# The last three steps of an attention loop and the first two batches of cross attention in one written-out order

**Profiler page.** The page is one execution under the profiler, slowest core; times in us unless marked ns, Lnnn a source line. Parts: engine busy times, 40 slices in busy tenths (PEclk is TensorE's granted clock), DMA queues, the critical chain, the costliest instruction groups (busy, mean ns, idle before and its releaser), DMA issues.

```text
span 893.0 us, 15397 instructions
## 1 busy us (share of the span) xinstructions
PE 836.5 (94%) x4956; PEld 685.7 (77%) x4956; DVE 652.5 (73%) x1276; ACT 524.5 (59%) x1386; POOL 557.4 (62%) x557
## 2 busy tenths in 40 slices
PE   4699999999999999999999999999999976799887
PEld 3688888888888888888888888888878842456555
DVE  7646877678777877686878687867787768777743
ACT  2656566666565656575656566656665524765663
POOL 0456676767675867685858676676776715555451
PEclk9999999999999999999999999999999999999999
DMA  7501011001100110111010101110000000000000
GB/s 248 151 26 48 19 46 45 25 24 36 37 25 24 36 37 25 37 36 36 13 48 24 36 13 48 42 29 27 25 24 25 1 1 1 1 13 13 12 25 36
DMA packets 26783, 31.68 MB, mean 35 GB/s; under 512 B 2624, under 2 KB 15168, under 8 KB 26704
## 3 DMA queue, kind: packets, MB, share of 16 engines
q1 hardware_dynamic: 26704, 30.70, 11.2%
HBM read 28.59 MB, written 2.10 MB: 34 GB/s over the span
## 4 chain that ended last, share of the span: by engine, by line
PE 83%; DVE 6%; ACT 4%; issue 4%; POOL 2%; DMA 1%; SPq 0%; ACTq 0%; DVEq 0%; POOLq 0%
PE bank L570 6%; PE bank L568 6%; PE bank L635 6%; PE bank L569 6%; PE bank L636 6%; PE bank L610 6%; PE bank L625 6%; PE bank L598 6%; PE bank L529 4%; PE bank L531 3%; PE bank L530 3%; PE bank L579 3%; PE bank L587 3%; PE bank L619 3%; PE bank L686 2%
## 5 line engine op out<-in xcount | busy, mean ns | idle before, releaser
L1716 POOL TENSOR_TENSOR qr<-qs,cst 128x512 f32<-128x512 f32 x64 | 83.1, 1298 | 150.1 <-ACT qs L1021 150.1
L568 PE MATMUL bank<-wq_hi,hT_hi 128*128 128x512 f32 x256 | 109.6, 428 | 0.0
L1021 ACT ACTIVATE qs<-bank 128x512 f32<-128x512 f32 x64 | 38.3, 598 | 120.7 <-PE bank L570 120.7
L1029 ACT ACTIVATE eq<-qs,qmx 128x128 f32<-128x128 f32 x256 | 99.7, 398 | 14.0 <-DVE qmx L1391 14.0
L635 PE MATMUL bank<-wo_hi,oF 128*128 128x512 f32 x256 | 104.9, 410 | 0.7 <-ACT oF L1054 0.7
L570 PE MATMUL bank<-wq_hi,hT_lo 128*128 128x512 f32 x256 | 101.0, 394 | 0.0
L636 PE MATMUL bank<-wo_lo,oF 128*128 128x512 f32 x256 | 100.8, 394 | 0.0
L569 PE MATMUL bank<-wq_lo,hT_hi 128*128 128x512 f32 x256 | 99.9, 390 | 0.0
L1391 DVE TENSOR_REDUCE qmx<-qs 128x4 f32<-128x512 f32 x64 | 43.8, 684 | 74.9 <-ACT qs L1021 74.9
L529 PE MATMUL bank<-wkv_hi,hT_hi 128*128 128x256 f32 x256 | 87.2, 341 | 8.2 <-ACT v L970 3.5
L1709 POOL TENSOR_TENSOR qswap<-qs,cst 128x256 f32<-128x256 f32 x128 | 91.7, 738 | 0.0
(11 more groups left out here) (212 smaller groups left out, 2353.4 us busy)
## 6 DMA issues: line engine op xcount, KB each, us to landing
raw<-in_Wq SPq DMA_DIRECT2D x32, 256.0 KB, 2.8
raw<-in_Wo SPq DMA_DIRECT2D x32, 256.0 KB, 2.6
xs<-in_x SPq DMA_DIRECT2D x8, 256.0 KB, 4.4
raw<-in_Wk SPq DMA_DIRECT2D x16, 128.0 KB, 2.3
raw<-in_Wv SPq DMA_DIRECT2D x16, 128.0 KB, 2.7
ctx_sb<-in_ctxT SPq DMA_DIRECT2D x4, 512.0 KB, 6.9
out_x<-fin SPq DMA_DIRECT2D x8, 256.0 KB, 2.0
raw<-in_AT SPq DMA_DIRECT2D x4, 256.0 KB, 2.5
```

What stands on the lines that cost most here:

```text
L568: pe.matmul(Qp[:, :], hi[c], wq_hi[k % 2][:, c, :], start=(c == 0), stop=False)
L1029: op = act.activation(eq[:, g, :], qs[:, g, :], ACT.Exp, bias=qmx[:, g:g + 1], accum_out=qsm[:, g:g + 1])
```

**Old kernel.**

| | before |
|---|---|
| runs, us | 898.81, 894.57, 897.99; median 897.99 |
| profiled execution, its own time, us | 894.83 |
| its span, us | 893.0 |
| busy in the span: TensorE, VectorE, GpSimd, ScalarE | 94%, 73%, 62%, 59% |

**Reference program.**

```python
def reference(x, ctx_4096, ...):
    x = x + _L0_attn_ref(_layernorm(x, axis=-1), L0_attn_Wq, L0_attn_Wk, L0_attn_Wv, L0_attn_Wo)
    x = x + _L0_xattn_ref(_layernorm(x, axis=-1), ctx_4096, ctx_4096, ...)
    x = x + _L0_ffn_ref(_layernorm(x, axis=-1), ...)
    return x

def _L0_attn_ref(hidden_states, Wq, Wk, Wv, Wo):
    ...
    o_lin = gla_scan(softmax(q), softmax(k), v, log_sigmoid(k) / 16)
    y = sliding_window_attn(rope(q), rope(k), v)
    o_ = (0.5 * y + 0.5 * o_lin).astype(jnp.bfloat16).astype(jnp.float32)
    return o_.transpose(0, 2, 1, 3).reshape(b, n, H * D) @ Wo

def _L0_xattn_ref(query, key, value, ...):
    q = Wq @ query + bq
    k = (Wk @ key + bk) @ proj_k
    v = (Wv @ value + bv) @ proj_v
    prob = softmax(einsum('bdhn,bdhk->bhnk', q, k) / HD ** 0.5)
    x = einsum('bhnk,bdhk->bdhn', prob, v)
    return Wm @ x + bm

def _L0_ffn_ref(x, A_w, B_w, Wq_w, keys):
    scores = (x @ Wq_w.T) @ keys.T
    gate = softmax over the 16 highest of 64 scores, 0 elsewhere
    return ((x @ A_w.T) * gate per rank-8 group) @ B_w.T * 2
```

**Change tried.** The loop over n stops at N - 1 on four engines, and the loop over s starts at 2. What stood in the drain steps and in s = 0 and 1 is written out once for each engine, in a new order that mixes the two parts. `rsqrt2(0)` and `newton(0)` move to earlier places in step N - 1; the masks `own_keys(0)` and `own_values(0)` move into the steps N - 3 and N - 2 on GpSimd. The rounding of the last weights (`hi(u)` of `units_at(N)`) moves from s = 0 to just before s = 2 on ScalarE, and the four `split_up` from s = 1 to s = 2 on GpSimd. No operation is added, taken away or changed in size.

```diff
-        for n in range(-1, N + 3):
+        for n in range(-1, N):
...
-        for s in range(B):
+        transpose_q(N - 1)
+        transpose_qe(N - 1)
+        transpose_p(N - 2)
+        scores(N - 1)
+        query(0)
+        mix(N - 2)
+        xscores(0, 0)
+        project_o(N - 3)
+        xscores(0, 1)
+        linear_scores(N - 1)
+        transpose_p(N - 1)
+        query(1)
+        xscores(0, 2)
+        mix(N - 1)
+        project_o(N - 2)
+        xtranspose(0)
+        xscores(0, 3)
+        vtranspose(0)
+        xtranspose(1)
+        xscores(1, 0)
+        project_o(N - 1)
+        xtranspose(2)
+        query(2)
+        xscores(1, 1)
+        xtranspose(3)
+        xscores(1, 2)
+        vtranspose(1)
+        xmix(0)
+        xtranspose(4)
+        xscores(1, 3)
+        xout(0)
+        xtranspose(5)
+
+        for s in range(2, B):
...
+            if n == N - 1:
+                rsqrt2(0)
...
+        copy_qrT(N - 1)
+        copy_query(0)
+        exp_s(N - 1)
+        copy_o(N - 2)
+        widen(N - 2)
+        xexp(0)
+        xexp(1)
+        copy_query(1)
+        copy_o(N - 1)
+        widen(N - 1)
+        copy_xt(0, 0)
+        xexp(2)
+        copy_vT(0)
+        copy_xt(0, 1)
+        xexp(3)
+        copy_xt(0, 2)
+        xexp(4)
+        copy_query(2)
+        copy_xt(0, 3)
+        xexp(5)
+        rsqrt2(1)
+        copy_vT(1)
+        copy_mix(0)
+        copy_xt(1, 0)
+        xexp(6)
+        copy_xt(1, 1)
+        xexp(7)
+        for u in units_at(N):
+            hi(u)
+
+        for s in range(2, B):
...
                 softmax_s(n - 1)
+                if n == N - 1:
+                    newton(0)
                 sum_s(n - 1)
...
+        normalise2(0)
+        decay_q(N - 1)
+        join(N - 2)
+        softmax_s(N - 1)
+        normalise2(1)
+        sum_s(N - 1)
+        xmax(0)
+        residual(N - 3)
+        xmax(1)
+        causal(N - 1)
+        join(N - 1)
+        xsum(0)
+        xmax(2)
+        moments(B - 3)
+        xsum(1)
+        residual(N - 2)
+        normalise2(2)
+        xmax(3)
+        xsum(2)
+        moments(B - 2)
+        xmax(4)
+        xsum(3)
+        residual(N - 1)
+        moments(B - 1)
+        variance(1)
+        xmax(5)
+        xsum(4)
+        normalise2(3)
+        xmax(6)
+        xsum(5)
+        newton(1)
+        xmax(7)
+        xsum(6)
+        second_residual(0)
+        stats3(0)
+
+        for s in range(2, B):
...
+            if n == N - 3:
+                pool.wait_ge(w_ps, N - B)
+                pool.wait_ge(hms_ok, 1)
+                pool.wait_ge(kvx_ok, 2)
+                own_keys(0)
+            if n == N - 2:
+                own_values(0)
...
+        normalise_p(N - 1)
+        xnorm(0)
+        own_keys(1)
+        xnorm(1)
+        own_values(1)
+        xnorm(2)
+        xnorm(3)
+        xnorm(4)
+        own_keys(2)
+        xnorm(5)
+        own_values(2)
+        xnorm(6)
+
+        for s in range(2, B):
...
-            if s == 1:
+            if s == 2:
                 split_up(0)
...
```

More of the change, by code:

```diff
@@ L723, in _ @@
                 transpose_p(n - 2)
-            if n == N + 1:
-                xscores(0, 0)
             if w in (1, 2) and m_kv is not None:
@@ L741, in _ @@
                 mix(n - 2)
[L742 to L746, removed]
             if n == 1:
@@ L858, in end_up @@
             low_parts(f_of[b], zgT_hi_of[b], zgT_lo_of[b], 1).then_inc(f_ps, 1)
-        for s in range(B):
+        transpose_q(N - 1)
[31 more added lines that the diff above has]
+        for s in range(2, B):
             fa, fb = s - 2, s - 3
-            if s:
-                xscores(s, 0)
-                xtranspose(NT * s - 2)
+            xscores(s, 0)
+            xtranspose(NT * s - 2)
             if fb >= 0:
                 end_down(fb)
-            if 1 <= s < END:
+            if s < END:
                 query(s + 1)
[L870 to L874, removed]
+            xscores(s, 1)
+            xtranspose(NT * s - 1)
+            tokens(fa)
             if fb >= 0:
@@ L877, in _ @@
             vtranspose(s)
-            if s:
-                xmix(s - 1)
+            xmix(s - 1)
             xscores(s, 2)
             xtranspose(NT * s)
[L883 to L886, removed]
+            router_scores(fa)
+            xout(s - 1)
             if fb >= 0:
@@ L893, in _ @@
                 end_up(fb)
-            if fa >= 0:
-                begin_down(fa)
+            begin_down(fa)
         xtranspose(NT * B - 2)
@@ L1124, in _ @@
                 act.activation(cp[:, :, :, :], Wp[:, :].rearrange("p (b a k) -> p a b k", b=B, a=2), ACT.Copy).then_inc(cp_ok, 1)
-            if n == N:
-                copy_query(0)
             if steps(n, 2):
                 copy_o(n - 2)
-            if n == N + 1:
-                xexp(0)
             if n == 1:
@@ L1160, in _ @@
                 copy_kv(m_kv, w - 1)
[L1161 to L1167, removed]
         def normalise3(b):
@@ L1247, in copy_f @@
             act.activation(fs[:, :], f_of[b][:, :], ACT.Copy, scale=SCALING).then_inc(fs_ok, 1)
-        for s in range(B):
+        copy_qrT(N - 1)
[28 more added lines that the diff above has]
+        for s in range(2, B):
             fa, fb, fc = s - 2, s - 3, s - 4
-            if s:
-                copy_xt(s - 1, 2)
+            copy_xt(s - 1, 2)
             if fc >= 0:
                 copy_f(fc)
[L1255 to L1258, removed]
+            normalise3(fa)
+            xexp(NT * s)
             if fb >= 0:
                 copy_z(fb)
-            if 1 <= s < END:
+            if s < END:
                 copy_query(s + 1)
[L1264 to L1267, removed]
+            copy_xt(s - 1, 3)
+            copy_h3T(fa)
             if fb >= 0:
                 copy_zT(fb)
-            if s:
-                xexp(NT * s + 1)
+            xexp(NT * s + 1)
             copy_vT(s)
-            if s:
-                copy_mix(s - 1)
+            copy_mix(s - 1)
             copy_xt(s, 0)
-            if fa >= 0:
-                copy_router_scores(fa)
+            copy_router_scores(fa)
             xexp(NT * s + 2)
             copy_xt(s, 1)
-            if fa >= 0:
-                exp_router(fa)
+            exp_router(fa)
             xexp(NT * s + 3)
-            if s == 0:
-                for u in units_at(N):
-                    hi(u)
         copy_xt(END, 2)
@@ L1534, in _ @@
                 max_q(n)
-            if n == N:
-                normalise2(0)
             if steps(n, 1):
                 decay_q(n - 1)
-            if n == N + 2:
-                xmax(1)
             if steps(n, 2):
@@ L1544, in _ @@
                 residual(n - 3)
-            if n == N + 1:
-                xmax(0)
             if steps(n, 0):
@@ L1577, in _ @@
                 variance(0)
[L1578 to L1582, removed]
         def xsum(t):
@@ L1662, in _ @@
                 choose_gate(fb)
[L1663 to L1668, removed]
+            xmax(NT * s)
+            xsum(NT * s - 1)
+            xmax(NT * s + 1)
             xsum(NT * s)
-            if s == 0:
-                newton(1)
             if s + 2 < B:
@@ L1678, in _ @@
             xsum(NT * s + 1)
-            if fa >= 0:
-                choose_mark(fa)
+            choose_mark(fa)
             xmax(NT * s + 3)
             xsum(NT * s + 2)
-            if s:
-                second_residual(s - 1)
-                stats3(s - 1)
+            second_residual(s - 1)
+            stats3(s - 1)
         choose_gate(END - 2)
@@ L1756, in normalise_k, with own_values @@
             pool.tensor_tensor(ek[:, :, :], ek[:, :, :], spread(krz[:, :], D), ALU.mult).then_inc(knorm_ok, 1)
+        def own_values(b):
+            if b:
+                pool.wait_ge(vbT_ps, b)
+            pool.tensor_tensor(vbd[:, :, :], kvx[:, 1, b, :].unsqueeze(1).broadcast_to([P, XG, XK]),
+                               spread(gmask, XK), ALU.mult).then_inc(vbd_ok, 1)
         def own_keys(b):
@@ L1790, in _ @@
                 normalise_p(n - 1)
[L1791 to L1795, removed]
             if w == 2:
@@ L1842, in finish @@
             pool.tensor_tensor(fin[:, b % 2, :], fs[:, :], xs[:, b, :], ALU.add).then_inc(fin_ok, 1)
-        own_values(0)
-        for s in range(B):
+        normalise_p(N - 1)
[11 more added lines that the diff above has]
+        for s in range(2, B):
             fa, fb, fc = s - 2, s - 3, s - 4
-            if s:
-                xnorm(NT * s - 1)
+            xnorm(NT * s - 1)
             if fb >= 0:
                 gated(fb)
-            if s == 1:
+            if s == 2:
                 split_up(0)
@@ L1856, in _ @@
                 finish(fc)
-            if fa >= 0:
-                lo_h3T(fa)
-            if s == 1:
+            lo_h3T(fa)
+            if s == 2:
                 split_up(1)
```

**After the run.** New time over old: 0.9885, so faster.

The changed kernel takes 888.70 us (median of five runs, 884.26 to 889.25) against 897.99 us before: ratio 0.9885, 95% interval 0.9857 to 0.9913, 9 to 10 us faster. The profiled execution has a span of 882.5 us against 893.0 us, 10.5 us less.

The account below looks back on a forecast made before the run. The prediction took VectorE's order-caused waits between attention and cross attention's third batch, 9.48 us, to bound the gain: 897.99 - 9.5 + 1.5, about 890 us, with 885.5 to 895.5 us holding it 8 times in 10.

Parts of the forecast that it names:

- the step that the forecast of 890 us rested on: Between attention loop's end and cross attention's third batch, mixed queues keep VectorE nearly always busy; third batch starts 9 to 10 us earlier.
- VectorE's waits as the bound of the gain: VectorE's five largest idle times before the third batch, 1.61, 3.79, 1.27, 1.05 and 1.76 us, together 9.48 us, bound the gain.
- VectorE as the limit afterwards: In the rewritten stretch up to the third batch, walking the new queues with old durations leaves VectorE nearly always busy.
- The small moves: Small Newton steps and key and value masks pulled into the attention loop, where GpSimd idles; no separate size given.
- 1.5 us for moved work and new stalls: Work moved into or ahead of the third batch mostly finds idle time; with new small stalls, 1.5 us on the path.
- an early item that stalls a whole queue: In-order queue stalls early: only 3 us of gaps filled, 6.2 us added, about 901 us; no chance of its own.

**Why the prediction was right, and which term was off.**

The kernel became 9 to 10 us faster because VectorE, which has the most work in the stretch where attention ends and cross attention begins, no longer waits there: in the profiled executions it had 10.32 us of listed waits and has none, with 33.67 and 33.96 us of work, and the stretch, from the first transposition of the attention loop's last step to the first maximum of the third batch (tile 8), is 9.81 us shorter. That these waits would go was the step that the forecast of 890 us rested on, and 888.7 us lies in its range. That the size came out so close is in part luck: about 1.6 us of the waits that the forecast counted came from a low clock of TensorE, which another trace of the same order does not show there, as the point on the clock below tells.

- **VectorE's waits as the bound of the gain.** The forecast added the five largest waits to 9.48 us and called that a bound. All waits of the stretch were 10.32 us, two small ones of 0.59 and 0.25 us among them that it left out, and all went, so the stretch gained more than the bound. That these waits were mostly waits of an order and not a lack of work is shown by putting attention's items first again on TensorE, ScalarE and VectorE in the changed kernel: 12.53 us of waits, 899.69 us, nothing left of the gain.
- **VectorE as the limit afterwards.** Five extra reductions of together 3 us, at the same item of VectorE's queue, moved tile 8's maximum by 2.54 us after the change. In the kernel before they moved it by -0.13 us; there they lay in a wait, and passed its end by 0.7 us, which a faster clock of TensorE in that trace hid.
- **The small moves.** The forecast named the earlier Newton steps and masks beside the order, without a price. Alone, in the kernel before, they left the time where it was (ratio 1.0015, 0.9994 to 1.0035). With the new order but without them the kernel took 893.75 us. So the order by itself is worth about half, and the other half needs both: the first cross-attention scores can stand early in TensorE's queue only if their mask is there; without it TensorE waited 3.84 us at them, with the output projection behind them.
- **The term that was mis-sized: 1.5 us for moved work and new stalls.** The four roundings on ScalarE (2.17 us) and the four splits on GpSimd went to or just ahead of the third batch, and the forecast put 1.5 us on the path. With that work moved forward again the third batch took 15.53 us instead of 15.99 us, and the kernel 888.37 us, the same time within its interval. So the term was half a microsecond at most in the batch, and nothing that the time shows. The chain that ended last does pass through the rounding for 2.17 us; a share of the chain is not yet a gain. Without the 1.5 us the sum would have been 888.5 us.
- **The rival of the forecast, an early item that stalls a whole queue** (901 us), did not come, but it is real: with the masks late the kernel lost 5 us.
- **The clock is a part of the gain, not its main cause.** TensorE's granted clock was 0.92 of full speed in the stretch before and 1.00 after. In the kernel before, the output projection behind VectorE's largest wait, 3.79 us, ran at the lower clock; in the same kernel with five extra reductions on VectorE the clock was 1.00 there, and the projection was done 1.59 us sooner. So about 1.6 us of that wait, and by estimate of the 9.81 us, are the clock's. At most, by estimate, it is some 3.6 us, the 0.08 of 45.26 us that the granted clock lacked in the stretch before. The rest is the order's: with the rounding and the splits moved forward the clock fell once, for about 4 us, in the stretch of the changed kernel too (twice in the stretch before), and tile 4's maximum still came 22.74 us after the common start, against 32.02 us before. What share the clock has in the medians is open, since only one execution of each kernel was traced.

**What to carry to other kernels.**

Where one phase drains and the next fills, find the engine with the most work in that stretch and add up its listed waits; here that sum, 10.32 us, was close to what a better order brought, 9.81 us, when the items of both phases were mixed in each queue. Look at TensorE's granted clock beside each wait, as part of a wait can be a slow matmul and not the order: here about 1.6 us. An item put early in a queue must have all its inputs early, on engines far from the limit too: 1.4 us of masks on GpSimd decided over about 5 us, some 4 us of it directly. Test a supposed limit by adding work to it at the same item of both versions; 2.54 of 3 us after, and at most 0.7 us before, says more than the busy shares. Check that the clock is the same in the traces that are compared.

**What the runs showed of the hardware.**

Two small VectorE instructions were stretched to the end of a GpSimd instruction that ran beside them. The first product of the early Newton step, 4 columns wide, took 0.97 us and ended at 715.21 us; GpSimd's product ended at 715.19 us. VectorE's timeline of the changed kernel:

```profile
714.24 0.97 DVE L1491 TENSOR_TENSOR nt<-y 128x4 f32<-128x4 f32 x1
715.25 0.16 DVE L1493 TENSOR_TENSOR nt<-nt,ve 128x4 f32<-128x4 f32 x1
```

and GpSimd's:

```profile
714.15 1.04 POOL L1774 TENSOR_TENSOR eq<-eq,qrz 128x512 f32<-128x512 f32 x1
```

The same product with GpSimd idle took 0.10 us at 744.08 us. A second case is a step of the same Newton iteration at 744.41 us, 0.91 us long, ending at 745.32 us beside a GpSimd product that ends at 745.30 us; with GpSimd idle the same step took 0.17 us at 715.44 us. The profile counts all of this time as VectorE's busy time. The Trainium skill, page "GPSIMD Engine Reference", section 1, Specifications, says that GpSimd's SBUF interfaces are shared with VectorE, with contention for VectorE instructions that have two SBUF inputs or run in a 2-port mode; the first case agrees, 0.97 us against 0.10 us for an instruction with two SBUF inputs.

TensorE's clock fell behind a wait in both kernels, but not at the same work. In windows of 10 us the granted clock, PEclk, the third number from the end, reads before:

```profile
714.00:724.00 10.00, 7.35 (x42) 5.35 (x40) 7.48 (x20) 3.94 (x9) 1.81 (x2) 1.00 0.00 0
724.00:734.00 10.00, 7.96 (x21) 4.45 (x22) 6.07 (x12) 2.00 (x4) 2.37 (x3) 0.83 0.01 2
```

and after:

```profile
734.00:744.00 10.00, 7.75 (x37) 3.93 (x36) 9.62 (x21) 4.79 (x11) 4.31 (x4) 1.00 0.01 2
744.00:754.00 10.00, 7.69 (x26) 3.20 (x24) 8.41 (x20) 8.04 (x19) 4.40 (x5) 0.83 0.00 0
```

Ahead of the fall TensorE had waited 2.49 us before (at 724.93 us) and 2.19 us after (at 749.06 us), and the score matmuls behind it took 2.05 and 1.91 us instead of 1.02 us, the lower of the clock's two levels, 1.2 instead of 2.4 GHz. These are the rows before:

```profile
724.93 0.66 PE L619 MATMUL bank<-cst,pw 128*128 128x128 f32 x4 [2.49 <-POOL pw L1730]
725.98 2.05 PE L686 MATMUL bank<-kbd,qx 128*128 128x512 f32 x2 [0.39 <-issue]
```

The wait alone did not decide it. In the kernel before with five extra reductions on VectorE the same transposition waited as long, and the clock stayed up:

```profile
726.59 0.66 PE L620 MATMUL bank<-cst,pw 128*128 128x128 f32 x4 [2.49 <-POOL pw L1737]
727.63 1.10 PE L687 MATMUL bank<-kbd,qx 128*128 128x512 f32 x2 [0.39 <-issue]
```

What made the difference no run shows.
